# Routing two units at a time in an attention and mixture-of-experts kernel

**Profiler page.** How to read it: one execution, slowest core, us unless ns; L and a number is a source line. 1 busy time by engine, 2 the same in 40 slices (tenths; PEclk the granted TensorE clock), 3 DMA queues, 4 the chain that set the end, 5 groups by cost and what they waited for, 6 DMA issues and landing times.

```text
span 689.8 us, 18733 instructions
## 1 busy us (share of the span) xinstructions
PE 617.0 (89%) x6430; PEld 361.3 (52%) x6430; DVE 558.1 (81%) x1724; ACT 482.8 (70%) x1110; POOL 443.7 (64%) x811
## 2 busy tenths in 40 slices
PE   3478899999999999999999999999997199999992
PEld 2345554555555555555555555554444156677782
DVE  7566799999999999899999999999952207776776
ACT  2326668888998988989989899898886144443531
POOL 5513343578888888788888888676676504445546
PEclk9757999999999999999999999999999579999998
DMA  5796989767747767576477476765110113433321
GB/s 116 153 215 163 235 211 242 211 155 177 176 105 225 181 126 214 139 173 169 112 183 182 112 165 182 120 167 117 43 47 15 51 42 93 113 98 96 111 71 41
DMA packets 143959, 95.70 MB, mean 139 GB/s; under 512 B 11884, under 2 KB 139717, under 8 KB 143864
## 3 DMA queue, kind: packets, MB, share of 16 engines
q1 hardware_dynamic: 138728, 85.82, 51.6%
q0 software_dynamic: 4096, 7.81, 3.6%
q10 hardware_dynamic: 1040, 0.87, 0.5%
HBM read 47.70 MB, written 45.74 MB: 135 GB/s over the span
## 4 chain that ended last, share of the span: by engine, by line
PE 64%; ACT 12%; DVE 8%; issue 5%; DMA 4%; POOL 4%; SPq 3%; ACTq 0%; POOLq 0%; DVEq 0%
PE ps_o L613 16%; PE ps_b L586 11%; ACT prob L850 8%; PE ps_a L1517 7%; PE ps_a L568 4%; PE ps_b L1511 4%; DVE mx L1056 3%; PE ps_f L527 3%; PE ps_m L631 2%; PE ps_f L517 2%; PE ps_a L1511 2%; PE ps_f L1511 2%; PE ps_f L522 2%; PE ps_m L659 2%; PE ps_m L644 2%
## 5 line engine op out<-in xcount | busy, mean ns | idle before, releaser
L1056 DVE TENSOR_REDUCE mx<-ps_a 128x2 f32<-128x512 f32 (+1 forms) x576 | 358.0, 654 | 35.3 <-PE ps_a L568 34.4
L850 ACT ACTIVATE prob<-ps_b 128x512 f32<-128x512 f32 (+1 forms) x576 | 302.4, 584 | 48.5 <-PE ps_b L586 46.9
L586 PE MATMUL ps_b<-qs,ks 59*128 59x256 bf16 (+1 forms) x1152 | 184.9, 269 | 10.6 <-ACT prob L850 2.8
L568 PE MATMUL ps_a<-ks,qs 56*128 56x256 bf16 (+1 forms) x1152 | 183.5, 272 | 10.4 <-DMA ks<-stack 6.0
L613 PE MATMUL ps_o<-prob,vp 128*32 128x256 f32 (+1 forms) x2304 | 152.5, 376 | 0.0
L586 PEld LDWEIGHTS ps_b<-qs,ks 59*128 59x128 bf16 x1152 | 78.5, 95 | 100.1 <-ACT prob L850 61.2
L1661 POOL DMA_INDIRECT out<-res,dest x64 | 62.3, 973 | 77.7 <-DVE res L1634 62.3
L1363 POOL DMA_INDIRECT routed<-row,slot x64 | 67.1, 1049 | 33.2 <-issue 29.8
L613 PEld LDWEIGHTS ps_o<-prob,vp 128*32 128x32 f32 x2304 | 57.8, 109 | 52.5 <-issue 31.8
L568 PEld LDWEIGHTS ps_a<-ks,qs 56*128 56x128 bf16 x1152 | 74.7, 95 | 19.1 <-DVE mx L1056 8.1
L1567 ACT ACTIVATE prob<-ps_b,b_sb 128x512 f32<-128x512 f32 x32 | 22.0, 687 | 55.7 <-PE ps_b L1511 54.3
(11 more groups left out here) (156 smaller groups left out, 1007.9 us busy)
## 6 DMA issues: line engine op xcount, KB each, us to landing
stack<-part SPq DMA_DIRECT2D x36, 384.0 KB, 3.6
qs<-stack SPq DMA_DIRECT2D x72, 192.0 KB
ks<-stack SPq DMA_DIRECT2D x72, 192.0 KB
stack<-part SPq DMA_DIRECT2D x36, 256.0 KB, 3.9
stack<-part SPq DMA_DIRECT2D x36, 128.0 KB, 4.6
routed<-empty SPq DMA_DIRECT2D x8, 520.0 KB, 4.8
rows_sb<-routed SPq DMA_DIRECT2D x16, 260.0 KB, 3.6
xt<-x SPq DMA_DIRECT2D x16, 256.0 KB, 2.9
```

Source lines behind the costliest of these rows:

```text
L568: ins = nc.tensor.matmul(ps_a[:, n % 3, qt * S:qt * S + keys.stop - keys.start], qs[half, b, hp, qt * P:(qt + 1) * P], ks[half, b, hp, key ...
L586: ins = nc.tensor.matmul(ps_b[:, 1 - e, kt * n:(kt + 1) * n], ks[half, u % STACKS, hp, kt * P:(kt + 1) * P], qs[half, u % STACKS, hp, quer ...
L850: nc.scalar.activation(prob[:, hp, half * n:(half + 1) * n], ps_b[:, half, 0:n], ACT.Exp).then_inc(exp_done, 1)
L1056: nc.vector.reduce_max(mx[:, u % 2, :, col], ps_a[:, n % 3].rearrange("p (t k) -> p t k", t=2)[:, :, 0:k], axis=AX).then_inc(max_done, 1)
```

**Timings so far.**

- median of 3 runs: 690.89 us (690.19 to 691.78)
- profiled execution, its own time: 691.63 us
- span of the profile: 689.8 us
- busy: TensorE matmul: 617.0 us (89%)
- busy: VectorE: 558.1 us (81%)
- busy: ScalarE: 482.8 us (70%)
- busy: GpSimd: 443.7 us (64%)
- shares of the chain that ended last: PE 64%, ACT 12%, DVE 8%, issue 5%, DMA 4%, POOL 4%

**Reference program.**

```python
xl, xg = _layer_norm(x, ln_l_g, ln_l_b), _layer_norm(x, ln_g_g, ln_g_b)   # x: 32 x 256 x 128
local = ...    # attention of 16 heads over the first 32 positions, across the batch
glb = ...      # attention of 16 heads over blocks of 32 batches, each with its 256 positions
x = _layernorm(x + local + glb)
tokens = x.reshape(-1, H)                            # 8192 tokens
C = -(-T // E)                                       # E = 8 experts, 1024 places each
gates = softmax(tokens @ Wg)
idx = argmax(gates, axis=1)
mask1 = one_hot(idx, E)
locations1 = cumsum(mask1, axis=0) - 1.0             # the token's place with its expert
mask1 = mask1 * (locations1 < C)                     # beyond 1024: dropped
gates1 = sum(gates * mask1, axis=1)
hidden = relu(expert_in @ W1 + b1)                   # per expert, 128 -> 512 -> 128
expert_out = hidden @ W2 + b2
x = _layernorm(x + gates1 * expert_out)              # back at the token's place
```

**Modification.** From the priorities on, routing runs once for two units (four token tiles); the last two units are routed singly. The row, slot and small routing buffers hold four tiles, and units pass through four row buffers instead of three. The counts of a pair take five matmuls, with broadcast masks and a column of zeros as a fifth tile; a single unit takes three. The four scatters of a pair are issued together: while GpSimd still normalizes inputs, at the end of the step behind the one that computes the places, later at the end of that step itself.

```diff
+SINGLES = 2
+ROWS = 4
+GT = 4
+def closes(u):
+    return routes(u) and (batch(u) % 2 == 1 or batch(u) >= B - SINGLES)
+def members(u):
+    return [u] if batch(u) >= B - SINGLES else [u - 1, u]
+def group(u):
+    g = batch(u)
+    return g // 2 if g < B - SINGLES else (B - SINGLES) // 2 + g - (B - SINGLES)
+def first_tile(u):
+    return 2 * (2 - len(members(u)))
+def tiles_of(u):
+    return slice(2, 4) if batch(u) % 2 == 1 or batch(u) >= B - SINGLES else slice(0, 2)
...
-    row = sb("row", [P, 3, 2, ROW])
+    row = sb("row", [P, ROWS, 2, ROW])
...
-            nc.tensor.matmul(ps_m[:, 0:2 * E], c["tri_bf"][:], mask[:].rearrange("p t e -> p (t e)"), start=True, stop=False)
-            nc.tensor.matmul(ps_m[:, E:2 * E], c["ones_bf"][:], mask[:, 0], start=False, stop=True)
-            nc.tensor.matmul(ps_m[:, 2 * E:3 * E], c["ones_bf"][:], mask[:, 0], start=True, stop=False)
-            nc.tensor.matmul(ps_m[:, 2 * E:3 * E], c["ones_bf"][:], mask[:, 1], start=False, stop=True).then_inc(counted, 1)
+            a = first_tile(u)
+            nc.tensor.matmul(ps_m[:, a * E:(GT + 1) * E], c["tri_bf"][:], mask[:, a:GT + 1].rearrange("p t e -> p (t e)"),
+                             start=True, stop=False)
+            for t in range(a, GT):
+                last = nc.tensor.matmul(ps_m[:, (t + 1) * E:(GT + 1) * E].rearrange("p (t e) -> p t e", e=E), c["ones_bf"][:],
+                                        mask[:, t:t + 1].to_broadcast([P, GT - t, E]), start=False, stop=(t == GT - 1))
+            last.then_inc(counted, 1)
...
                 if there(u - 1):
-                    if routes(u - 3):
-                        pe.wait_ge(counts_copied, batch(u - 3) + 1)
+                    if closes(u - 3):
+                        pe.wait_ge(counts_copied, group(u - 3) + 1)
                     else:
+                        if routes(u - 3):
+                            pe.wait_ge(logits_read, batch(u - 3) + 1)
                         wait(pe, y_ready, u - 1)
                         pe.wait_ge(mT_ready, min(u + 1, U))
                     turn_o(u - 1)
...
-        def number_rows(g):
+        def number_rows(u):
-            act.wait_ge(scattered[g % 3], 32 * (g // 3))
-            act.wait_ge(row_numbered, g)
-            tok = row[:, g % 3, :, D + 1]
-            nc.scalar.activation(tok, tok, ACT.Copy, bias=float(3 * S)).then_inc(row_numbered, 1)
+            b = batch(members(u)[0]) % ROWS
+            for m in members(u):
+                act.wait_ge(scattered[batch(m) % ROWS], 32 * (batch(m) // ROWS))
+            act.wait_ge(row_numbered, group(u))
+            tok = row[:, b:b + len(members(u)), :, D + 1]
+            nc.scalar.activation(tok, tok, ACT.Copy, bias=float(ROWS * S)).then_inc(row_numbered, 1)
...
-            if routes(u - 3):
+            if closes(u - 3):
                 copy_counts(u - 3)
...
-            if routes(u - 2) and batch(u - 2) >= 3:
-                number_rows(batch(u - 2))
+            if closes(u - 2) and batch(u - 2) >= ROWS:
+                number_rows(u - 2)
...
-            if routes(u - 2):
+            if closes(u - 2):
                 gate_exp(u - 2)
...
-            if at == (5, 1) and routes(u - 3):
+            if at == (5, 1) and closes(u - 3):
                 pick_slot(u - 3)
...
-            for t in range(2):
-                pool.indirect_dma_start(out=routed, out_offset=bass.IndirectOffsetOnAxis(ap=slot[:, g % 3, t:t + 1], axis=0),
-                                        in_=row[:, g % 3, t, :], in_offset=None, bounds_check=T - 1,
-                                        oob_is_err=False).then_inc(scattered[g % 3], 16)
+            for m in members(u):
+                b = batch(m) % ROWS
+                for t in range(2):
+                    pool.indirect_dma_start(out=routed, out_offset=bass.IndirectOffsetOnAxis(ap=slot[:, b, t:t + 1], axis=0),
+                                            in_=row[:, b, t, :], in_offset=None, bounds_check=T - 1,
+                                            oob_is_err=False).then_inc(scattered[b], 16)
+        def turns_input(u):
+            return first_pair(u) is not None and first_pair(u) + 1 < NPAIR
...
-            if routes(u - 3):
+            if closes(u - 3):
                 queue_places(u - 3)
             if first is not None and first + 1 < NPAIR:
                 input_deviation(first + 1)
                 normalize_input(first + 1)
             if second is not None:
                 third_part(second)
-            if routes(u - 3):
+            if closes(u - 4) and turns_input(u - 1):
+                scatter(u - 4)
+            if closes(u - 3) and not turns_input(u):
                 scatter(u - 3)
```

More of the change, by code:

```diff
@@ L114, in build @@
             tri_bf=sb("tri_bf", [P, P], BF16), ones_bf=sb("ones_bf", [P, P], BF16),
-            tokid=sb("tokid", [P, 2]), slot0=sb("slot0", [P, 2, E]), prio=sb("prio", [P, 2, E]), base=sb("base", [P, 2, E]),
+            tokid=sb("tokid", [P, 2]), slot0=sb("slot0", [P, 2, E]), prio=sb("prio", [P, GT, E]), base=sb("base", [P, 2, E]),
             empty=sb("empty", [P, T // P // 8, ROW]))
@@ L180, in layer @@
     scale2 = sb("scale2", [P, 2])
-    row = sb("row", [P, 3, 2, ROW])
+    row = sb("row", [P, ROWS, 2, ROW])
     o1 = sb("o1", [P, 2, D])
     lmax = sb("lmax", [P, 2])
[L184 to L195, removed]
+    shifted = sb("shifted", [P, GT, E])
+    gexp = sb("gexp", [P, GT, E])
+    gsum = sb("gsum", [P, GT])
+    pri = sb("pri", [P, GT, E])
+    pmax = sb("pmax", [P, GT])
+    mask = sb("mask", [P, GT + 1, E], BF16)
+    count = sb("count", [P, GT + 1, E])
+    loc = sb("loc", [P, 2, GT, E])
+    beyond = sb("beyond", [P, GT, E])
+    place = sb("place", [P, GT, E])
+    locslot = sb("locslot", [P, GT, E])
+    slot = sb("slot", [P, ROWS, 2], U32)
     ps_b = ps("ps_b", [P, 2, 2 * S])
@@ L288, in layer @@
     slot_ready = sem("slot_ready")
-    scattered = [sem("scattered0"), sem("scattered1"), sem("scattered2")]
+    scattered = [sem(f"scattered{b}") for b in range(ROWS)]
     tail = experts(nc, ctx, c, expert_weights, routed, out, scattered, o1_stored,
@@ L464, in _ @@
         for name, src in needed_last.items():
-            sp.dma_start(c[name][:], src).then_inc(last_loaded, 16)
+            sp.dma_start(c[name][:, 0:2] if name == "prio" else c[name][:], src).then_inc(last_loaded, 16)
+        sp.dma_start(c["prio"][:, 2:4], needed_last["prio"]).then_inc(last_loaded, 16)
         load_x(4)
@@ L650, in turn_x1 @@
             for qt in range(2):
-                last = nc.tensor.transpose(ps_m[:, S + qt * P:S + (qt + 1) * P], row[:, batch(u) % 3, qt, 0:D], c["ident"][:])
+                last = nc.tensor.transpose(ps_m[:, S + qt * P:S + (qt + 1) * P], row[:, batch(u) % ROWS, qt, 0:D], c["ident"][:])
             last.then_inc(x1_turned, 1)
@@ L655, in logits @@
             if u == LU:
-                pe.wait_ge(last_loaded, 16 * len(needed_last))
+                pe.wait_ge(last_loaded, 16 * (len(needed_last) + 1))
             pe.wait_ge(turned_copied, u + 2)
@@ L663, in count_tokens @@
         def count_tokens(u):
-            pe.wait_ge(mask_ready, batch(u) + 1)
-            if u == LU:
+            pe.wait_ge(mask_ready, group(u) + 1)
+            if group(u) == 0:
                 pe.wait_ge(routing_set, 1)
-            nc.tensor.matmul(ps_m[:, 0:2 * E], c["tri_bf"][:], mask[:].rearrange("p t e -> p (t e)"), start=True, stop=False)
-            nc.tensor.matmul(ps_m[:, E:2 * E], c["ones_bf"][:], mask[:, 0], start=False, stop=True)
-            nc.tensor.matmul(ps_m[:, 2 * E:3 * E], c["ones_bf"][:], mask[:, 0], start=True, stop=False)
-            nc.tensor.matmul(ps_m[:, 2 * E:3 * E], c["ones_bf"][:], mask[:, 1], start=False, stop=True).then_inc(counted, 1)
+            a = first_tile(u)
[5 more added lines that the diff above has]
+            last.then_inc(counted, 1)
         def fill(u, hp):
@@ L715, in fill @@
                     pe.wait_ge(mT_ready, u + 2)
-                elif not there(u - 1) and routes(u - 3):
-                    pe.wait_ge(counts_copied, batch(u - 3) + 1)
+                elif not there(u - 1) and closes(u - 3):
+                    pe.wait_ge(counts_copied, group(u - 3) + 1)
                 if there(u - 1):
@@ L880, in norm_again @@
             for t in range(2):
-                last = nc.scalar.activation(o1[:, t], row[:, g % 3, t, 0:D], ACT.Copy, scale=scale2[:, t:t + 1])
+                last = nc.scalar.activation(o1[:, t], row[:, g % ROWS, t, 0:D], ACT.Copy, scale=scale2[:, t:t + 1])
             last.then_inc(o1_ready, 1)
-        def number_rows(g):
-            act.wait_ge(scattered[g % 3], 32 * (g // 3))
-            act.wait_ge(row_numbered, g)
-            tok = row[:, g % 3, :, D + 1]
-            nc.scalar.activation(tok, tok, ACT.Copy, bias=float(3 * S)).then_inc(row_numbered, 1)
+        def number_rows(u):
[5 more added lines that the diff above has]
```

(115 more changed lines are left out.)

**Outcome.** New time over old: 1.0070, so slower.

The changed kernel takes 694.88 us (median of 12 runs), the kernel before 691.05 us in the same comparison; the ratio is 1.0070 with a 95% interval of 1.0051 to 1.0090, so the change makes the kernel slower by 4.8 us (3.5 to 6.2); the two medians alone lie 3.8 us apart. The profiled execution took 693.89 us, its span is 692.1 us.

The account below looks back on a forecast made before the run. TensorE was taken to set the pace in the long middle. Gains of 2.3, 2.4 and 1.5 us (6.2 together) against losses of 1.8 and 2.5 us gave -1.9 us: 689.0 us, between 685.0 and 694.0.

Parts of the forecast that it names:

- The pace in the middle: Long middle, one attention unit about every 13 us: TensorE's matmuls set the pace, with ScalarE's exponentials now and then.
- The counts and the renumbering as gains: On the middle's chain: five counting matmuls per pair instead of eight save 2.3 us; twelve units without ScalarE's renumbering, 2.4 us.
- The last units as a gain: Last units, where the copy of the counts delays the copy of the attention output: an estimated 1.5 us saved.
- The late scatters as a loss: From unit 28 on, four scatters end past the unit, ahead of variance and row-maxima splitting: 0.6 us in three units, 1.8 us.
- That four in one go are the burden: On GpSimd, a pair's two added scatters put 2.8 us more in one go, delaying what stands behind them.
- The end of routing as a loss: End of routing: two added scatters delay the next variance, on the chain, by up to 2.8 us, likeliest 2.5 us.
- The strongest way to the other side: Renumbering and counts return nothing, late fours hold TensorE 1.5 us each: -2.3 + 4.5 + 2.8 = +5.0 us, 695.9 us; slower had chance 0.32.

**Why the prediction was wrong.**

The forecast was 689.0 us, 1.9 us faster, within 685 to 694; the kernel takes 694.88 us and became slower by 4.8 us (ratio 1.0070). The main cause: four scatters issued in one go hold GpSimd's one order of work, and with it the next variance. That cost 4.0 of the 4.8 us, in two places. Units 31 and 33 (a unit of 256 rows is counted from its first exponential to that of the next) grew by 1.16 us each, since their four scatters can start only when the pair's slots have been picked, late in the unit before, and run over its end. From the end of unit 35, the last one, to the last scatter it takes 1.72 us more, since the two added scatters stand straight ahead of the last variance. The units up to 30 grew by 0.9 us together, most of it 0.06 us in each even unit, where a pair's counts now stand.

The forecast missed by 6.7 us, and most of that is not the scatters: in the middle 4.7 us were to be gained, and 0.9 us were lost.

- **The pace in the middle.** That TensorE sets it, with the chain going over ScalarE's exponentials now and then, was right: with 5.1 us less of VectorE's and 17.2 us less of GpSimd's work no unit in the middle became shorter but unit 16, whose wait for a store varies by itself.
- **The counts and the renumbering as gains (2.3 and 2.4 us).** This step failed. Both stood on the chain of waits, the four matmuls that count a unit's tokens by expert with 0.19 us and ScalarE's renumbering of the rows with 205 ns, and I took their length for what their removal would return; of the renumbering's 205 ns the chain itself holds only 0.07 us. An odd unit without its counting matmuls takes 12.65 us as before: the next score matmul stands 2.69 us behind the unit's first exponentials in both kernels, behind the counting matmuls in one and behind an exponential in the other. An even unit without the renumbering has the next exponential 0.38 us behind the start of the copy of the row maxima, as before; the copy alone takes 0.36 us. A second way to the same place was as long in each case. And the counts, which I summed per pair, stand in one unit now: that unit grew by 0.06 us, and its fellow gave nothing back.
- **The last units as a gain (1.5 us).** The mechanism, that the copy of the counts delays the copy of the attention output, was right; the size was an estimate with no row behind it, and too large. In the changed kernel that copy starts 0.08, 0.29 and 0.23 us earlier in units 31, 33 and 35. With the groups of four moved one unit on, these units take 0.07, 0.30 and 0.24 us less than before, 0.6 us together; in the changed kernel only the last of these shows, as the late row maxima cover the others.
- **The late scatters as a loss (1.8 us).** The mechanism was right: variance, row maxima, TensorE's turn of them (5.42 us into unit 33 before, 6.60 us after). It was 1.16 us in two units, 2.3 us, in place of 0.6 us in three. The group of unit 28 runs only 0.32 us into unit 29, where the splitting of the row maxima still ends 0.41 us ahead of the turn, and unit 29 kept its 12.65 us.
- **That four in one go are the burden.** Only half of it holds. The kernel before, with the late scatters in fours and no pairing, keeps units 31 and 33 at 12.41 us, as the first two start before the second slot is picked (GpSimd idle 0.80 us ahead of them instead of 2.00). The changed kernel with the same fours one unit later, where they start 5.6 us into it, has 12.34 and 12.11 us. What costs in these units is when a group may start; behind unit 35 it is the two more scatters.
- **The end of routing as a loss (2.5 us).** Right in kind, 1.72 us in size. With the last four units routed singly it is back (20.13 us from the end of unit 35 to the last scatter, against 20.19 before and 21.91 in the changed kernel), and fours alone in the kernel before bring it (21.73 us). Two more scatters took 2.5 us and not 2.8, and I overlooked the 0.99 us for which GpSimd idled there before.
- **The strongest way to the other side (+5.0 us)** had the direction and the two losses right; that its total came so near is in part luck. It still counted 2.3 us for the counting matmuls, which did not come, and took 1.5 us in three units and 2.8 us at the end, where it was 1.16 us in two and 1.72 us.

With the last ten units routed singly, so that eleven pairs are left and no group of four falls in the units from 30 on, the kernel is where it was (ratio 0.9987, 0.9965 to 1.0008): the pairing by itself gains nothing measurable either.

**What to carry to other kernels.**

A piece on the chain of waits is worth its length only if no second wait ends at the same point; look what the next instruction on the chain would wait for without it, above all in stages where two engines hand work to and fro. When work is bundled, ask at which moment the last of its inputs comes and what stands behind the bundle in the same engine's order: here a bundle of 5 us that could start only 9 us into a unit of 12.5 us ran over, and the same bundle 5.6 us into the next unit did not. Ask also how long that engine idled there before, as so much of the bundle is free. Where total times scatter by a few us, lengths of repeated units read from the traces, here from unit 4 on equal to some 0.02 us between two executions of one kernel, save in the unit that waits for a store, settle what totals can't.

**What the runs showed of the hardware.**

Scatters issued back to back on GpSimd start 1.29 and 1.27 us apart from the second on (490.66, 491.95 and 493.22 us), 0.97 to 0.98 us each with 0.30 us of idle time ahead of each, and 1.44 us from the first to the second. The end of such a record is not the landing: the last one of the changed kernel ends at 551.68 us, and the chain counts 2.21 us from its start at 550.71 us for the transfer, to 552.92 us. The Trainium skill (Perfetto Trace Analysis, section "DMA Instruction — SWDGE (GPSIMD)") says the same of these records: they end when GpSimd has written its last descriptor, and the moving of the data is not in them. The trace agrees as far as the landing, 1.24 us behind the record's end; that it is the writing of descriptors that holds GpSimd here follows from the Trainium skill alone.

A small ScalarE operation was free on a busy ScalarE: the renumbering of 205 ns started 0.27 us into the 0.37 us copy before it and ended past the start of the exponential behind it, and without it the exponential still followed the start of the copy by 0.38 us.
